# A fused attention and mixture-of-experts kernel: upper visit with two norm groups' roots on GpSimd, two in fewer gaps, and ten double blocks loaded in the first piece

**Profile.** How to read it: one execution, slowest core, us unless ns; L and a number is a source line. 1 busy time by engine, 2 the same in 40 slices (tenths; PEclk the granted TensorE clock), 3 DMA queues, 4 the chain that set the end, 5 groups by cost and what they waited for, 6 DMA issues and landing times.

```text
span 406.8 us, 9678 instructions
## 1 busy us (share of the span) xinstructions
PE 359.0 (88%) x2624; PEld 319.1 (78%) x2624; DVE 320.0 (79%) x1647; ACT 304.3 (75%) x682; POOL 226.5 (56%) x251
## 2 busy tenths in 40 slices
PE   3898999999999999998689899999989999999800
PEld 3677888888888878798588799988889999978600
DVE  3666999999999999886768666655599999999940
ACT  3587888888888878895687588475689999887710
POOL 5000255555555554554667777777533757777771
PEclk9999999999999999999699899999999999999955
DMA  8494521211211215510272866335669554111110
GB/s 245 148 313 180 148 62 45 66 63 60 62 54 53 60 54 119 143 42 29 79 206 82 236 163 170 108 107 131 227 199 319 164 140 126 54 55 52 39 40 0
DMA packets 39970, 47.25 MB, mean 116 GB/s; under 512 B 5667, under 2 KB 35238, under 8 KB 39664
## 3 DMA queue, kind: packets, MB, share of 16 engines
q1 hardware_dynamic: 32272, 28.80, 25.5%
q0 software_dynamic: 7648, 17.85, 12.6%
HBM read 26.18 MB, written 20.84 MB: 116 GB/s over the span
## 4 chain that ended last, share of the span: by engine, by line
PE 32%; DVE 31%; ACT 14%; issue 7%; DMA 6%; POOL 5%; SPq 3%; POOLq 0%; ACTq 0%; DVEq 0%
PE bank L1579 9%; PE bank L1778 7%; PE bank L1542 3%; PE bank L1586 3%; DMA x_in<-in_x 2%; DVE attn L1053 2%; DVE idx L1027 2%; DVE resid L974 2%; ACT w_s L902 2%; PE bank L1563 2%; PE bank L1685 2%; SPq L494 2%; ACT q_sq L735 2%; DVE zrec L1050 2%; DVE k_sq_lo L1089 2%
## 5 line engine op out<-in xcount | busy, mean ns | idle before, releaser
L648 POOL DMA_INDIRECT lower_rows<-rows_now x64 | 67.8, 1059 | 59.4 <-ACT rows_now L714 41.0
L689 POOL DMA_INDIRECT out<-w_s,to_token x70 | 68.5, 978 | 37.6 <-ACT w_s L902 21.7
L1579 PE MATMUL bank<-blk_xT_hi,xT_hi 128*128 128x256 f32 x208 | 63.9, 307 | 1.0 <-DVE blk_xT_lo L945 0.7
L845 ACT ACTIVATE silu_g<-bank 128x512 f32<-128x512 f32 (+1 forms) x88 | 44.6, 507 | 21.2 <-PE bank L1586 14.5
L1778 PE MATMUL bank<-w_s,hidden 128*128 x416 | 57.8, 283 | 2.6 <-DVE blk_in L1370 1.2
L1579 PE MATMUL bank<-blk_xT_hi,xT_lo 128*128 128x256 f32 x208 | 59.3, 285 | 0.0
L1579 PE MATMUL bank<-blk_xT_lo,xT_hi 128*128 128x256 f32 x208 | 59.2, 285 | 0.0
L1778 PEld LDWEIGHTS bank<-w_s,hidden 128*128 128x128 f32 x416 | 52.1, 197 | 5.0 <-issue 4.6
L1360 DVE TENSOR_TENSOR hidden<-silu_g,bank 128x512 f32<-128x512 f32 x52 | 35.6, 685 | 23.3 <-PE bank L1579 13.9
L641 POOL TENSOR_TENSOR rstd<-var_eps,minus_half 128x4 f32<-128x4 f32 x16 | 17.0, 1064 | 51.4 <-DVE var_eps L963 47.5
L668 POOL DMA_INDIRECT upper_rows<-x_all x40 | 38.4, 960 | 12.2 <-issue 9.1
(11 more groups left out here) (270 smaller groups left out, 1013.2 us busy)
## 6 DMA issues: line engine op xcount, KB each, us to landing
x_in<-in_x SPq DMA_DIRECT2D x16, 256.0 KB, 2.9
x_all<-in_x SPq DMA_DIRECT2D x16, 256.0 KB, 5.4
blk_in<-upper_rows SPq DMA_DIRECT2D x13, 260.0 KB, 4.9
x_all<-upper_rows SPq DMA_DIRECT2D x13, 260.0 KB
w_s<-in_w SPq DMA_DIRECT2D x1, 2048.0 KB, 10.6
blk_in<-lower_rows SPq DMA_DIRECT2D x14, 132.0 KB, 3.2
x_all<-upper_rows SPq DMA_DIRECT2D x14, 130.0 KB
upper_rows<-fill_upper SPq DMA_DIRECT2D x13, 130.0 KB, 3.7
```

The costliest lines, as they stand in the source:

```text
L648: pool.indirect_dma_start(out=lower_rows[:, :], out_offset=bass.IndirectOffsetOnAxis(ap=rows_now[:, d % 2, t, SLOT_NOW:SLOT_NOW + 1].bitca ...
L689: pool.indirect_dma_start(out=out_rows_v[:, :], out_offset=bass.IndirectOffsetOnAxis(ap=to_token[:, s:s + 1], axis=0), in_=out_rows[:, s % ...
L845: nc.scalar.activation(silu_g[:, p, 0:wide], B[GATE_BANKS[p]][:, 0:wide], ACT.Silu).then_inc(d_silu, 1)
L1579: mm = nc.tensor.matmul(B[bank][:, c * PAIR:(c + 1) * PAIR], weights[:, p, cols], rows[:, p, :], start=(n == 0), stop=(n == 2))
```

**Starting point.**

- median of 3 runs: 407.57 us
- profiled execution, its own time: 408.54 us
- its span: 406.8 us
- mean granted TensorE clock: 0.965
- busy: TensorE, VectorE, ScalarE, GpSimd: 88%, 79%, 75%, 56%
- upper stores L689, x70, mean: 978 ns
- power of four columns on GpSimd, L641 x16, mean: 1064 ns
- lower stores from the ring, issue to landing, median: 2.8 us
- GpSimd from one store's start to the next, lower / upper visit: 1.27 / 1.28 us

**Task.**

```python
# x: (32, 256, 128), 8 experts, inner width 256
x = layernorm(x + linear_attention(x))        # 16 heads of 8
probs = softmax(x @ router_w.T)
weights, indices = top_k(probs, 2); weights /= weights.sum() + 1e-6
gate, up = split(x @ w13[e]);  y[e] = (silu(gate) * up) @ w2[e]
x = layernorm(x + sum over the two chosen experts of weight * y[e])   # eps 1e-5
...
```

**Patch.** AHEAD, the number of blocks in the first piece, goes from 6 to 10. The roots of norm groups 0 and 1 become one power on GpSimd each, placed ahead of stores 0 and 1, with VectorE adding epsilon before and forming the shift three gaps later. Group 2 runs three steps of its chain in a gap and group 3 two (one before); the two first groups had two. The weighing of block 0 moves ahead of the gate product of block 1.

```diff
-AHEAD = 6
+AHEAD = 10
-QUICK = (0, 1, 14, 15, 16)
+PACE = {2: 3, 3: 2, 14: 2, 15: 2, 16: 2}
+POOL_ROOTS = (0, 1)
+POOL_WAIT = 3
...
         def norm_pace(k):
-            return 2 if k in QUICK else 1
+            return PACE.get(k, 1)
         def norm_steps(gap):
-            for k in range(len(NORM_SIZES)):
+            for k in POOL_ROOTS:
+                if gap - norm_start(k) in (0, POOL_WAIT):
+                    yield k, (gap - norm_start(k)) // POOL_WAIT
+            for k in range(len(POOL_ROOTS), len(NORM_SIZES)):
...
+                gaps = POOL_WAIT if k in POOL_ROOTS else (NORM_STEPS - 1) // norm_pace(k)
+                ready = (norm_start(k) + gaps) // GAPS + 1
...
+            def root(k):
+                some = slice(NORM_ENDS[k] - NORM_SIZES[k], NORM_ENDS[k])
+                pool.wait_ge(f_eps, k + 1)
+                nc.gpsimd.tensor_tensor(rstd2[:, some], var_twice[:, some], minus_half[:, 0:NORM_SIZES[k]],
+                                        ALU.pow).then_inc(pl_root, 1)
             for s in range(SUBS):
+                if s < len(POOL_ROOTS):
+                    root(s)
                 pool.wait_ge(f_fin, s + 1)
...
+            def inverse_std_by_pool(k, step):
+                if step == 0:
+                    dve.wait_ge(f_mv, NORM_ENDS[k])
+                    nc.vector.tensor_scalar(var_twice[:, some], meanvar2[:, some, 1], LN_EPS, None,
+                                            ALU.add).then_inc(f_eps, 1)
+                else:
+                    dve.wait_ge(pl_root, k + 1)
+                    nc.vector.scalar_tensor_tensor(shift2[:, some], meanvar2[:, some, 0], -1.0, rstd2[:, some],
+                                                   ALU.mult, ALU.mult).then_inc(f_shift, 1)
...
             for j in range(BLOCKS + 6):
+                if j == 1:
+                    weigh_upper(0)
                 if j < BLOCKS:
                     gate_up(1, j)
...
                 for b in downs(j):
-                    weigh_upper(b)
+                    if b > 0:
+                        weigh_upper(b)
```

More of the change, by code:

```diff
@@ L400, in moe_kernel @@
         f_token, f_shift, f_fin = (sem(n) for n in ("f_token", "f_shift", "f_fin"))
+        f_eps, pl_root = sem("f_eps"), sem("pl_root")
         x_tok = x.rearrange("(n h) (p t) d -> n p h t d", n=GROUPS, h=2, t=2)
@@ L461, in finish_slots @@
             for k, size in enumerate(NORM_SIZES):
-                ready = (norm_start(k) + (NORM_STEPS - 1) // norm_pace(k)) // GAPS + 1
+                gaps = POOL_WAIT if k in POOL_ROOTS else (NORM_STEPS - 1) // norm_pace(k)
+                ready = (norm_start(k) + gaps) // GAPS + 1
                 for n in range(size):
@@ L1507, in inverse_std @@
                     root_done[k, step] = len(root_done) + 1
+            def inverse_std_by_pool(k, step):
+                some = slice(NORM_ENDS[k] - NORM_SIZES[k], NORM_ENDS[k])
+                if step == 0:
[6 more added lines that the diff above has]
+                                                   ALU.mult, ALU.mult).then_inc(f_shift, 1)
             def roots(gap):
                 for k, step in norm_steps(gap):
-                    inverse_std(k, step)
+                    if k in POOL_ROOTS:
+                        inverse_std_by_pool(k, step)
+                    else:
+                        inverse_std(k, step)
             for b in range(LEAD):
```

**Estimate beforehand.** TensorE paces the upper visit to 384 us and GpSimd's stores end it; -1.8 + 0.8 + 2.5 - 0.5 + 1.7 = +2.7 us, or +0.5 without more stores, weighed to +1.9: 409.5 us, range 405.9 to 411.4.

**Effect.** Slower: a run takes 0.64% more time than it did.

The changed kernel took 409.5 us (median of 19 runs, 407.48 to 412.25) against 407.16 us before (19 runs): a ratio of 1.0064, interval 1.0048 to 1.008. It is slower by 0.64%, some 2.6 us.

What follows compares the result with a forecast made beforehand.

Steps and rivals of the forecast that it cites:

- two more stores: Upper visit's first loads: the table's wait needs two more lower stores; all terms then sum to +2.7 us.
- no more stores: Upper visit's first loads: the table's wait needs no further lower stores; the sum was stated as +0.5 us.
- +1.0 us for the loads: Start of the upper visit: bubble, row numbers, two more stores and the partly passed-on delay taken together, +1.0 us.
- What ends the kernel: Upper visit: TensorE paces it up to 384 us; GpSimd's gapless row stores, waiting for step 14's normalised rows, end it.
- The bubble at block 6, -1.8 us: Upper visit: TensorE's loss at block 6, loaded behind all lower stores, goes with ten blocks first, -1.8 us.
- Reading ten row numbers, +0.8 us: Before the first upper load: SyncE reads ten row numbers, not six, at 0.21 us each, +0.8 us.
- Two more stores needed, +2.5 us: SyncE's wait before the first upper loads: block 9's expert, not block 5's, most likely needs two more stores, +2.5 us.
- The delay reaches TensorE, 0.5 us less: Start of the upper visit: TensorE already waited for block 1, so the loads' delay reaches it nearly whole, -0.5 us.
- GpSimd's power behind the first store, +1.7 us: Upper visit, group 1: its power waits behind store 0, delaying VectorE's gate product of block 4, +1.7 us.
- The faster groups only fill GpSimd's gaps: Upper visit: faster roots of groups 0 to 3 only fill GpSimd's earlier gaps; no term in the sum.

**Why the prediction was right, and where its steps missed.**

The main cause of the 0.64% is VectorE. The roots' new order and pace make it wait where its gate products should run, and TensorE waits behind it. With six blocks in the first piece and only the roots changed the kernel is 0.41% slower; with ten blocks but GpSimd's second power put ahead of the first store and groups 2 and 3 at their old pace (both repairs, below) it is 0.04% slower (interval -0.16 to +0.25%). The smaller cause is on the side of the loads: ten blocks in one piece with the old roots are 0.24% slower (interval 0.02 to 0.47%).

The forecast of 409.5 us met the median, and that is partly luck. It was a mean between two cases, weighted by eye. For the case that came true, two more stores, the sum was +2.7, which gives 410.3 us on the 407.57 that it started from; the kernel before then had a median of 407.16. (For no more stores the terms add up to +0.2, not to the +0.5 stated.) The halves match too: +1.0 us for the loads against a measured 0.24% or 1.0 us, and +1.7 for VectorE against 0.41% or 1.7 us. But inside each half errors cancelled, as follows.

What ends the kernel. The prediction said that GpSimd's row stores set the end and follow TensorE at step 14. Right: in the changed kernel's trace they run without a gap from 328.41 us to the last one at 396.14, and in every experiment the store of step 14 has an idle time of 2.65 to 2.79 us before it, with none above 0.33 us behind it.

The bubble at block 6, -1.8 us. TensorE's wait for block 6 did go. Its worth was overrated, for two reasons. The 1.8 us came from one execution of 408.54 us, 1.4 above the median; with six blocks in the first piece and the new roots the trace has no wait there, as SyncE was past the lower stores 2.8 us after the start of the last one, not 4.6. And loading blocks 6 to 9 early, behind a wait of their own and with the old roots, brought 0.23% or 0.9 us (interval 0.07 to 0.38%), as VectorE's old chains then lengthen two block steps by 1.1 us in all. How often the bubble occurs stays open.

Reading ten row numbers, +0.8 us. Mis-sized: the load of the six took 0.74 us and that of the ten 0.96 to 1.13, so +0.2 to +0.4. A price per number doesn't hold at all: seven numbers took 1.47 us in the trace before and 1.48 in the changed kernel's, more than ten.

Two more stores needed, +2.5 us. Right, down to the store: the wait ended at 280.0, 2.64 us after the start of the store at 277.38, ten before the last one; before, it was the store twelve before the last. Counted from the start of the last lower store, the first load starts at -8.4 us, before it was -11.2. What the term left out is the spread of the landing. With ten blocks and the old roots, and with both repairs on VectorE, the same store took 4.43 and 4.08 us to land, and the first load starts at -6.5 and -6.9.

The delay reaches TensorE, 0.5 us less. Mis-sized for the profiled run, and in other runs a mechanism was missed. From the end of the last lower product to the first product of the upper visit passed 1.4 us before. The profiled run of the changed kernel has 2.2, at full clock, so at most 0.8 of the 2.8 us reached TensorE, not nearly all; with both repairs on VectorE it is 2.0, also at full clock. Three kernels with the same loads (ten blocks with the old roots, the changed kernel with groups 2 and 3 at the old pace, and the changed kernel with the power alone moved ahead) have 3.4 to 3.7, and in each the granted clock falls to 0.5, which is 1.2 GHz, for some 3 us behind the gap. (The loads hang on GpSimd's stores, so the gap is also long where TensorE was far ahead of these: it ended its lower visit 4.5 us ahead of the last store's start before, 6.8 and 7.0 in the last two of the three.) From the first product to block 3's transposes these three take 4.3 to 4.7 us where the runs at full clock take 3.1 to 3.2: 1.2 to 1.5 us more. The Trainium skill, page "TensorE: Matmul & The Clock Gate", section "What's actually happening", has the throttled state as the default, released by activity; these traces agree: with ten blocks and the old roots the clock was 0.50 from 290 to 292 us, behind the gap, and 0.97 from 292 to 296, after TensorE had been busy again. That the 19 runs' median lies 2 us above the profiled run fits this, but no trace of such a run shows it.

GpSimd's power behind the first store, +1.7 us. The mechanism was right and the size near: VectorE waited 2.41 us and TensorE 1.05, and moving the power ahead of the store gave back 0.31% or 1.3 us. The power itself took 0.72 us, not 1.04.

The faster groups only fill GpSimd's gaps. This step failed: the prediction put them at nothing. Three steps of a chain in one gap depend on each other and start 0.20 us apart, where a single step leaves VectorE 0.08 us later. In the trace of the changed kernel TensorE waits 0.57 us in the step of block 6 and 0.43 us in that of block 8 behind them. At the old pace both stalls are gone, and the ratio falls from 1.0064 to 1.004, with overlapping intervals. The stall of 0.57 us is not theirs alone: it is gone too where only the power is moved ahead of the store. The Trainium skill, page "VectorE: DVE Perf Modes", section "The DRAIN you can't avoid", reports that with eight copies a semaphore behind each cost nothing extra. These traces, on operations of about 0.17 us, differ: one that waits for the one ahead starts 0.12 us later than one that doesn't, so here the measurement decides.

**What to carry to other kernels.**

When an engine is nearly full, moving a short chain to another engine helps only if the answer is there before the wait stands in the queue: here one store ahead of the power cost 1.3 us, and changing the order alone gave it back. Packing dependent steps closer buys earlier results for twice the engine time (three steps held VectorE for 0.49 us in one gap, and 0.22 where each had a gap of its own); ask first whether anyone waits for them. And a larger first piece of loads inherits the strictest condition of its last member: issue the members that were ready before, then wait again. And a gap read from one trace belongs to that execution: compare its time with the median before pricing it.

**What the runs showed of the hardware.**

A small VectorE operation on 128x2 to 128x6 elements (about 0.17 us) that waits for the one ahead starts 0.20 us after it; one that does not lets the next start after 0.08 us (302.31, 302.52, 302.72, then an independent one at 302.80).

TensorE at full clock came out of gaps of 1.4 to 2.2 us between products, with a few transposes in them, at full clock, and out of gaps of 3.4 to 3.7 us at half clock (eight traces).

An indirect store of the same 128 rows landed 2.53 to 2.77 us after its start in three traces and 4.08 and 4.43 us in two.

A power of 128x2 elements on GpSimd took 0.70 to 0.72 us against 1.06 for 128x4.
